# Second-layer recurrent attention: other PSUM banks, a smaller gate broadcast, output rows without a transposition back

## The diff under test

- The keys are turned into bank 3 (before: 0), the turned attention rows go to bank 0 (before: 6), the fills of a segment to banks 1, 0, 1 (before: 3, 0, 1); the waits move with them.
- The gate is spread by four products of 32 rows and 256 columns into two banks, in place of one of 128 rows and 512 columns. The gate is kept as odds, exp(beta), in `diag_gz`, and the values are multiplied by 1 - gate as they leave their bank, so GpSimd's multiplication by 1 - gate goes away.
- The output rows are made with the attention rows as the stationary operand, so the copy of `y_t` and its transposition go away.
- The keys are placed in the order of the queries, and the values' store to DRAM is four transfers in place of one.
- ScalarE places the attention rows after it has kept the fill of keys, no longer at the start of the segment; VectorE scales the output rows first.

```diff
+                        v.tensor_scalar(gate_e, gate_e, ODDS_TOP, None, ALU.min).then_inc(mo.gated, 1)
                         v.wait_ge(mo.gated, 3)
-                        v.reciprocal(gate_e, gate_e).then_inc(mo.gated, 1)
+                        v.tensor_scalar(one_less_gate[:], gate_e[:, 0:DK], 1.0, None, ALU.add).then_inc(mo.gated, 1)
...
-        LATER_BANKS = (3, 0, 1)
+        LATER_BANKS = (1, 0, 1)
+        K_TURNED, ATT_TURNED = 3, 0
...
-                    sp.dma_start(vd[b * TOK + f // 2 * P:b * TOK + (f // 2 + 1) * P, f % 2 * 512:(f % 2 + 1) * 512],
-                                 v_stage[:, i % 2, :]).then_inc(v_stored[i % 2], 16)
+                    heads = vd[(4 * b + f // 2) * P // T4:(4 * b + f // 2 + 1) * P // T4].rearrange("r (c u w) -> u r c w", u=T4, w=DK)
+                    for u in range(T4):
+                        sp.dma_start(heads[u, :, f % 2 * CH // 2:(f % 2 + 1) * CH // 2],
+                                     v_stage[u:P:T4, i % 2, :].rearrange("r (c w) -> r c w", w=DK)).then_inc(v_stored[i % 2], 16)
...
-                    heads = vd[m * SEG:(m + 1) * SEG].rearrange("(j g l u) (c w) -> g l (u c) j w", g=2, l=2, u=T4, w=DK)
+                    heads = vd[m * HEADS1:(m + 1) * HEADS1].rearrange("(j l g) (c w) -> g l c j w", g=2, l=2, w=DK)
...
-                        for h, halves in enumerate((tokens[:, :, 0:4:3, :], tokens[:, :, 1:3, :])):
+                        for h, halves in enumerate((tokens[:, :, 0:4:3, :], tokens[:, :, 2:0:-1, :])):
...
-                    if m and (m - 1) // NSEG < BATCH - 1:
-                        pe.wait_ge(a.kept_act, kept_by_act((m - 1) // NSEG + 1, A_SEGMENT * ((m - 1) % NSEG)))
...
                 def turn_k(m):
+                    pe.wait_ge(a.sdiff_done, m + 1)
                     if m:
                         pe.wait_ge(a.sk_done, m)
-                        pe.wait_ge(a.kept_act, kept_by_act((m - 1) // NSEG + 1, A_SEGMENT * ((m - 1) % NSEG) + 1)
-                                   if m - 1 < SEGMENTS - NSEG else 16 * BATCH)
-                    turn(k_t, m, 0, a.k_turned)
+                    turn(k_t, m, K_TURNED, a.k_turned)
 
                 def spread_gate(m):
 
                     pe.wait_ge(a.diag_done, rows_so_far(m))
-                    pe.wait_ge(a.kept_dve, min(FILLS + m + 1, FILLS * BATCH))
-                    pe.matmul(bank[1], half_ones[:], diag_gz[:].rearrange("p g v -> p (g v)"),
-                              start=True, stop=True).then_inc(a.gb_done, 1)
+                    if rows_so_far(m) > 1:
+                        pe.wait_ge(a.att_mem_done, rows_so_far(m) - 1)
+                    if m >= 3:
+                        pe.wait_ge(a.y_scaled, (m + 1) // 2 - 1)
+                    for q in range(4):
+                        rows_q = slice(q * 32, (q + 1) * 32)
+                        mm = pe.matmul(bank[6 + q % 2][HALVES[q // 2], 0:256], half_ones[rows_q, HALVES[q // 2]],
+                                       diag_gz[rows_q], start=True, stop=True)
+                    mm.then_inc(a.gb_done, 1)
...
                 def memory_rows(m):
                     pe.wait_ge(a.sq_done, rows_so_far(m))
                     pe.wait_ge(a.mem_g_done, rows_so_far(m))
-                    pe.wait_ge(a.att_t_done, 4 * m)
-                    if m >= 3:
-                        pe.wait_ge(a.y_scaled, (m + 1) // 2 - 1)
...
                 def turn_att(m):
-                    pe.wait_ge(a.att_done, m + 1)
+                    pe.wait_ge(a.dot_done, m + 1)
+                    pe.wait_ge(a.kept_act, kept_by_act((m + 1) // NSEG + 1, A_SEGMENT * ((m + 1) % NSEG) + 1)
+                               if m + 1 < SEGMENTS - NSEG else 16 * BATCH)
                     if m:
                         pe.wait_ge(a.att_t_done, 4 * m)
                     if has_memory(m):
+                        pe.wait_ge(a.att_done, rows_so_far(m))
                         pe.wait_ge(a.att_mem_done, rows_so_far(m))
                     for j in range(PAIRS):
-                        mm = pe.transpose(bank[6][:, j * P:(j + 1) * P],
+                        mm = pe.transpose(bank[ATT_TURNED][:, j * P:(j + 1) * P],
...
                     for c in range(CH // 2):
-                        mm = pe.matmul(bank[7][:, 0:P], wo_t[:, c, :],
-                                       att_t[:, i % 2, c].rearrange("p g (m w) -> p m g w", w=2 * T4),
+                        mm = pe.matmul(bank[7][:, 0:P], att_t[:, i % 2, c].rearrange("p m g u -> p (m g u)"), wo_t[:, c, :],
                                        start=(c == 0), stop=(c == CH // 2 - 1))
                     mm.then_inc(a.y_done, 1)
-
-                def turn_back(i):
-                    pe.wait_ge(a.y_t_done, i + 1)
-                    pe.transpose(bank[7][:, 0:P], y_t[:], ident[:]).then_inc(a.y_turned, 1)
...
                     turn_probs(m)
-                    if m >= 4 and m % 2 == 0:
-                        turn_back(m // 2 - 2)
                     if filling:
+                        if m:
+                            pe.wait_ge(a.kept_dve, FILLS + m)
                         fill(b + 1, A_SEGMENT * n)
                     if has_memory(m - 1):
                         memory_rows(m - 1)
                     new_memory(m)
                     if filling:
+                        if m >= 2:
+                            pe.wait_ge(a.att_t_done, 4 * (m - 1))
                         fill(b + 1, A_SEGMENT * n + 1)
                     if m + 1 < SEGMENTS:
                         scores(m + 1)
                     values(m)
                     if filling:
-                        pe.wait_ge(a.kept_dve, FILLS + m)
+                        pe.wait_ge(a.kept_act, kept_by_act(b + 1, A_SEGMENT * n))
                         fill(b + 1, A_SEGMENT * n + 2)
                     if m:
                         turn_att(m - 1)
...
-                    to = placed_keys(k_t[:, b % 2], f) if what == K else placed(q_t[:, b % 2], f)
+                    to = placed((q_t, k_t)[what][:, b % 2], f)
                     act.activation(to, chunked(fill_bank(b, p)), ACT.Copy).then_inc(a.kept_act, 1)
 
                 def place_att(m):
                     act.wait_ge(a.a_turned, m + 1)
                     if m >= 4:
                         act.wait_ge(a.y_done, m // 2 - 1)
-                    turned = bank[6].rearrange("p (m h c u) -> p m h c u", m=GH, h=2, u=T4)
+                    turned = bank[ATT_TURNED].rearrange("p (m h c u) -> p m h c u", m=GH, h=2, u=T4)
                     for g in range(2):
                         for h in range(2):
-                            act.activation(att_t[HALVES[h], m // 2 % 2, :, g, m % 2 * 32:m % 2 * 32 + 32].rearrange("p c (m u) -> p m c u", u=T4),
+                            act.activation(att_t[HALVES[h], m // 2 % 2, :, m % 2, g:HEADS1:2, :].rearrange("p c m u -> p m c u"),
                                            turned[HALVES[g], :, h], ACT.Copy).then_inc(a.att_t_done, 1)
-
-                def keep_y(i):
-                    act.wait_ge(a.y_done, i + 1)
-                    if i:
-                        act.wait_ge(a.y_turned, i)
-                    act.activation(y_t[:], bank[7][:, 0:P], ACT.Copy).then_inc(a.y_t_done, 1)
 
                 def exp_probs(m):
                     act.wait_ge(a.sdiff_done, m + 1)
...
                 for m in range(SEGMENTS):
                     b, n = m // NSEG, m % NSEG
                     filling = b + 1 < BATCH
-                    if m >= 2:
-                        place_att(m - 2)
-                    if m >= 4 and m % 2 == 0:
-                        keep_y(m // 2 - 2)
                     act.wait_ge(a.k_turned, m + 1)
                     if m:
                         act.wait_ge(a.dm_done, m)
-                    act.activation(sk[:].rearrange("p j c -> p (j c)"), bank[0], ACT.Relu, scale=-1.0).then_inc(a.neg_k_done, 1)
+                    act.activation(sk[:].rearrange("p j c -> p (j c)"), bank[K_TURNED], ACT.Relu, scale=-1.0).then_inc(a.neg_k_done, 1)
...
                         keep_fill(b + 1, A_SEGMENT * n)
+                    if m >= 2:
+                        place_att(m - 2)
...
-                    g.tensor_tensor(diag_gz[:], gate_diag[:], rz[:].unsqueeze(2).to_broadcast([P, GH, DK]),
+                    g.tensor_tensor(diag_gz[:], gate_diag[:], rz[:].unsqueeze(2).to_broadcast([P, GH, DK // 2]),
                                     ALU.mult).then_inc(a.diag_done, 1)
...
-                def gated(m):
+                def add_memory(m):
                     g.wait_ge(a.dot_done, m + 1)
-                    if m >= 2:
-                        g.wait_ge(a.a_turned, m - 1)
-                    g.tensor_tensor(att[:, m % 2], att_dot[:], one_less_gate[:], ALU.mult)\
-                     .then_inc(a.gated_done if has_memory(m) else a.att_done, 1)
...
-                        v.wait_ge(v_stored[i % 2], 16 * (i // 2))
```

(108 more changed lines are left out.)

## The computation

```python
def _L1_attn_ref(x, Wq, Wk, Wv, Wout, betas):
    H, DK, DV, SEG, D = (16, 64, 64, 64, 128)
    ...
    gate = jax.nn.sigmoid(betas)
    def step(carry, seg):
        mem, z = carry
        q, k, v = seg
        sq = jax.nn.elu(q) + 1.0
        sk = jax.nn.elu(k) + 1.0
        z = z + sk.sum(axis=-2, keepdims=True)
        scores = jnp.einsum('bhsd,bhtd->bhst', q, k) * scale
        att_dot = jnp.einsum('bhst,bhtv->bhsv', jax.nn.softmax(scores, axis=-1), v)
        att_mem = jnp.einsum('bhsd,bhdv->bhsv', sq, mem) / jnp.einsum('bhsd,bhdv->bhsv', sq, z)
        mem = mem + jnp.einsum('bhsd,bhsv->bhdv', sk, v)
        att = gate * att_mem + (1.0 - gate) * att_dot
        y = att.reshape(B, SEG, H * DV) @ Wout.T
        return ((mem, z), y)
    ...
# the whole: two layers of x = x + attention(layernorm(x)) * silu(ffn(layernorm(x)))
```

## The kernel as it stood

| | |
|---|---|
| median of 3 runs | 1486.23 us (1481.14 to 1498.04) |
| profiled execution | 1479.81 us, span 1478.1 us |
| busy over the span | PE 80%, DVE 62%, ACT 57%, POOL 26% |
| 930 to 1440 us (the segments with fills) | of 510 us: PE 467.1, DVE 382.2, ACT 357.9, POOL 184.2; granted clock 0.98 |
| 430 to 870 us (another stage) | of 440 us: PE 338.1; granted clock 0.83 |
| ACT `k_t<-ps` (L1480), 128x512 | 1051 ns each |
| PE `ps<-diag_gz,half_ones` (L1357) | 112 records, 616 ns each, 10.4 us idle before them |
| PE `ps<-ident,y_t` (L1423) | 32 records, 274 ns each |

### One profiled run, no edit

One profiled execution on the slowest core, in us unless ns is written; L12 is line 12 of the kernel. 1 busy time (PEld: TensorE's weight loads), 2 busy tenths in 40 slices (PEclk: granted clock), 3 DMA queues, 4 the chain that ended last, 5 costly groups with the idle time before them and its releaser, 6 DMA issues. The chain is left out here.

```text
span 1478.1 us, 35077 instructions
## 1 busy us (share of the span) xinstructions
PE 1183.1 (80%) x14065; PEld 718.6 (49%) x14065; DVE 910.7 (62%) x2165; ACT 837.3 (57%) x1361; POOL 386.5 (26%) x324
## 2 busy tenths in 40 slices
PE   6539896478687887878785489999999999999866
PEld 5327675123232333333233246666666666666655
DVE  6760231322777866677656527777777777777764
ACT  1204342277566766766661137677767676767663
POOL 3007001212313222131301003333333333333343
PEclk9999999599798998989895599999999999999998
DMA  9201211000000000000000013222222222222210
GB/s 272 69 2 46 66 33 31 1 1 14 9 6 14 0 13 7 6 12 2 14 6 8 0 64 83 63 63 63 63 63 63 63 63 64 63 63 63 63 35 7
DMA packets 120064, 60.64 MB, mean 41 GB/s; under 512 B 77577, under 2 KB 108659, under 8 KB 119921
## 3 DMA queue, kind: packets, MB, share of 16 engines
q1 hardware_dynamic: 117872, 54.92, 13.3%
q0 software_dynamic: 2048, 3.71, 0.9%
HBM read 33.53 MB, written 25.56 MB: 40 GB/s over the span
## 5 line engine op out<-in xcount | busy, mean ns | idle before, releaser
L963 ACT ACTIVATE probs<-ps 128x1024 f32<-128x1024 f32 x256 | 251.7, 1028 | 39.0 <-PE ps L803 38.4
L817 PE MATMUL ps<-probs,v_aug 128*32 128x512 f32 x1024 | 150.4, 662 | 0.7 <-ACT probs L963 0.7
L1559 POOL TENSOR_TENSOR att<-att,att_mem 128x512 f32<-128x512 f32 x56 | 71.3, 1274 | 245.3 <-DVE att_mem L1623 245.3
L803 PE MATMUL ps<-qk_t 32*128 32x512 f16 x512 | 99.5, 415 | 42.1 <-ACT probs L963 39.6
L1553 POOL TENSOR_TENSOR att<-att_dot,one_less_gate 128x512 f32<-128x512 f32 x64 | 83.8, 1310 | 130.9 <-DVE att_dot L1605 130.9
L803 PEld LDWEIGHTS ps<-qk_t 32*128 32x128 f16 x512 | 23.3, 92 | 184.5 <-ACT probs L963 108.1
L497 ACT ACTIVATE x<-ps,b_t 128x512 f32<-128x512 f32 (+2 forms) x88 | 50.3, 585 | 100.0 <-PE ps L443 98.7
L1500 ACT ACTIVATE prob<-prob 128x512 f32<-128x512 f32 x64 | 40.4, 631 | 116.6 <-DVE prob L1594 116.6
L1489 ACT ACTIVATE att_t<-ps 64x256 f32<-64x256 f32 x256 | 96.6, 377 | 16.6 <-PE ps L1408 11.8
L1480 ACT ACTIVATE k_t<-ps 128x512 f32<-128x512 f32 x64 | 67.1, 1048 | 31.0 <-PE ps L1321 30.6
L830 PE MATMUL ps<-wgu_t,xq_t 128*128 128x352 f32 x128 | 59.9, 602 | 23.1 <-DVE ffn_h L1062 21.2
(11 more groups left out here) (276 smaller groups left out, 2627.5 us busy)
## 6 DMA issues: line engine op xcount, KB each, us to landing
vd<-v_stage SPq DMA_DIRECT2D x64, 256.0 KB, 2.0
v_rows<-vd SPq DMA_DIRECT2D x256, 64.0 KB, 2.5
xs<-zeros SPq DMA_DIRECT2D x1, 2240.0 KB, 10.9
rows<-xs SPq DMA_DIRECT2D x7, 320.0 KB, 5.8
ys<-rows SPq DMA_DIRECT2D x7, 320.0 KB, 2.5
x<-in_L_attn_x SPq DMA_DIRECT2D x8, 256.0 KB, 4.7
x_b<-in_L_attn_x SPq DMA_DIRECT2D x8, 256.0 KB, 2.9
out<-x_all SPq DMA_DIRECT2D x32, 64.0 KB, 2.0
```

What stands on the lines that cost most here:

```text
L803: mm = pe.matmul(bank[2 * (m % 2) + k], qk_t[rows_j, g, 1, kb * P:(kb + 1) * P], qk_t[rows_j, g, 0, :], start=True, stop=True)
L817: mm = pe.matmul(bank[4][32 * j:32 * j + 32, :], v_aug[:, kb, g * HG + j, :], probs0[:, (m - 1 + j // 2) % 4, j % 2 * TOK:(j % 2 + 1) * TO ...
L963: act.activation(probs0[:, m % 4, :], ps[:, 2 * (m % 2):2 * (m % 2) + 2, :].rearrange("p a n -> p (a n)"), ACT.Exp, scale=SCALE0).then_inc ...
L1559: g.tensor_tensor(att[:, m % 2], att[:, m % 2], att_mem[:], ALU.add).then_inc(a.att_done, 1)
```

## Forecast, written ahead of the run

TensorE was taken to bound the loop while projections remain, busy 467.1 of 510 us. +27 us over some 54 segments, 4 to 6 us back at the end, perhaps 2 us for stores: 1506 us predicted, between 1474 and 1530 us.

## Measured

The edit cost 0.91% of the run time.

| | before | after |
|---|---|---|
| median | 1480.67 us (20 runs, 1471.3 to 1498.04) | 1493.41 us (20 runs, 1480.89 to 1500.33) |
| ratio | | 1.0091, 95% interval 1.0067 to 1.0114 |
| profiled execution | 1479.81 us | 1500.33 us, span 1498.6 us |

The account below looks back on a forecast made before the run.

Parts of the forecast that it names:

- The main cause: Query fill in bank 0 waits until ScalarE has placed the attention rows; TensorE stands still about 1.1 us in each segment.
- The gap: From key fill to query fill: TensorE's work 1.17 us, ScalarE's keeping and placing 2.2 to 2.3 us with the handover.
- The net in the segments with fills: New wait less savings: +0.5 us in each of some 54 segments, +27 us.
- The savings: Shorter gate's product, no transposition back, most waits for the values' bank gone from TensorE's path: about 0.6 us a segment.
- those for the values' bank: TensorE's waits for the values' bank, most of them expected to go, within the 0.6 us a segment.
- The gate's product: Four new products on separate parts of the array overlap: about 0.5 us, where the product takes 0.86 us now.
- The mis-sized term: Last eight segments, without fills, and the shorter preparation of the gate: give back some 4 to 6 us.
- What was called off the path: GpSimd's multiplication, the shorter key placement and the stores lie off TensorE's path.
- The finer stores: Ahead of the first segment: the values' finer stores may cost 2 us.
- The clock: TensorE's clock, 0.98 here and 0.83 in a less busy stage: a risk on the slow side.

## Afterwards

### Why the prediction was right, and where it missed

**The main cause.** The prediction said that the changed kernel would be slower because the fill of queries, now in the bank where the turned attention rows lie, has to wait until ScalarE has placed these rows, about 1.1 us in each of 54 segments. This is what happened, at the forecast size: TensorE stood still there 54 times for 57.9 us in all, 1.07 us each. With ScalarE's placing put back to the start of the segment, and nothing else changed, this wait was gone and the kernel took 1465.3 us instead of 1493.4; with only half of the rows placed, in the changed order, the wait was 14.2 us and the kernel took 1451.2 us. The measured slowing is this wait, less what the rest of the change saves. The late placing with the turned rows left in their old bank was not tried, so the wait is shown for the two together.

**The gap was read from the right rows.** TensorE's work between the two fills is 1.17 us, ScalarE's work in the same place was forecast as 2.2 to 2.3 us from the mean durations of the instructions before; the chain after shows 2.14 us. Adding up an engine's fixed order of work from one handover to the next was enough.

**The net in the segments with fills was somewhat too large.** 0.5 us more a segment was forecast, 27 us in all; measured were 21.9 us, 0.4 us a segment. The savings, forecast at 0.6 us a segment, were (57.9 - 21.9) / 54 = 0.67 us. TensorE's time other than waiting fell by 18.1 us, and its waits other than the new one by 17.9 us (57.9 new, 40.0 more in all): those for the values' bank ahead of the gate's product (10.3 us) vanished, and those for VectorE's `sk`, which stands behind the keys' exponential, fell from 11.1 to 2.7 us. The prediction named the first and left out the second. The savings were also not the same in each segment. The old waits had lain almost all in the segments without output rows (28 of 31 us), and there the savings paid for the new wait in full (240.3 us before, 240.1 after, for 28 of them); in those with output rows they paid little of it (268.3 and 290.4 us).

**The gate's product.** The four products were forecast at 0.5 us against 0.86 us of the single one. The next group starts 0.59 us after them, and the gap ahead of them grew from 0.44 us (start of the keys' turning to start of the product, where it did not wait for the values' bank) to 0.53 us, or 0.64 us in the segments in which output rows have to be scaled first. So the product saved 0.27 us, and the gap took back 0.09 to 0.20 us of it. They do overlap: four of 256 columns one after the other, at the pace of the single one (0.86 us for 512 columns), would take about 1.7 us, an estimate. The Trainium skill, "TensorEngine Tiling (Array Packing)", Key Properties, has separate tiles working in parallel; the trace agrees, with 0.59 us in place of 1.7. The same list of the Trainium skill says that a change of tiling mode drains the engine; no run here separates that from the 0.09 us more ahead of the products.

**The mis-sized term was the end.** The prediction gave the last eight segments and the shorter preparation of the gate together 4 to 6 us, and took nothing there from the new order. The part after the fills alone gave back 11.5 us (59.8 to 51.3 us over seven segments, and 26.6 to 23.6 us behind them). The same move that costs time in the segments with fills pays there: with no query fill to wait for the rows, the keys' exponential no longer stands behind 1.6 us of placing. With the placing put back early these parts took 57.9 and 26.8 us again, so 9.8 of the 11.5 us belong to it. This, with the smaller net above, is why the kernel ended 13 us or 0.9% slower, when slower by over 1% was held the likeliest (0.58, against 0.25 for within 1%).

**The distance between 1506 and 1493 us has two more sources.** The terms of the prediction add up to 24 us (27, less 5, and 2 for the stores), 1510 us from the median of three that it started from, 1486.2 us; it said 1506 without a reason for the 4 us. And that median lay 5.6 us above the 1480.7 us of 20 runs. The change itself was forecast at 20 to 24 us and measured at 12.7.

**What was called off the path.** GpSimd's multiplication was put off the path, and in the kernel before it was: without it the segments with fills took 506.5 us instead of 508.6. In the changed kernel a multiplication put back on spare tiles cost 8 us in the medians, of which the profiles place 3.9 us in the segments with fills and leave the rest open. So it was free where TensorE bound the loop, and not quite in the changed kernel, where TensorE then waited 18 us for two instructions of VectorE that had held it for under 1 us. The finer stores were forecast at 2 us, once, ahead of the first segment: the first segment's new memory waited 2.5 us for its values, where it was 0.7 us. These 1.8 us are part of the 21.9; in the other three kernels with the finer stores the wait was 1.2 to 2.6 us, and no run has the stores changed alone. The clock, named as a risk, did not fall in the loop: 0.99 from 900 to 1440 us, 0.98 before.

**What stays open.** About 2 us of the 13 lie ahead of the first segment or in the spread of the runs. The single profiles show first maxima from 883 to 893 us, also between kernels whose code up to there is the same, so the small systematic part can't be told from this.

### What to carry to other kernels

When a bank changes hands, add up the other engine's whole fixed order between the release of one user and the next, here 0.6 + 1.6 us of ScalarE against 1.17 us of TensorE, and compare it with the work of the waiting engine; work saved elsewhere in the loop shortens the loop and leaves this gap as it is. Where work is put in the order and which bank it holds are two choices, to be made together: the same move of ScalarE's placing lost 36.5 us where the next write to its bank came soon and gained 9.8 us where none did, so in a loop with two kinds of turns an order chosen for each is worth trying (no run here did). An instruction that nothing waits for can still slow another engine's work: VectorE's 0.68 us became 1.30 us beside one on GpSimd.

### What the runs showed of the hardware that was not expected

GpSimd and VectorE slowed each other where both read two operands from SBUF at once. Before, in a segment with fills, GpSimd began first and VectorE's instruction took twice its 0.68 us (timeline of the kernel before; start us, us, engine, line):

```profile
1201.66 0.68 DVE L1585 COPY v_stage<-ps 128x512 f32<-128x512 f32 x1
1201.83 1.26 POOL L1553 TENSOR_TENSOR att<-att_dot,one_less_gate 128x512 f32<-128x512 f32 x1 [1.10 <-DVE att_dot L1605]
1202.26 1.38 DVE L1668 SCALAR_TENSOR_TENSOR sq_t<-q_t,sq_t 128x512 f32<-128x512 f32 x1
...
1428.94 0.68 DVE L1668 SCALAR_TENSOR_TENSOR sq_t<-q_t,sq_t 128x512 f32<-128x512 f32 x1
1429.10 1.65 POOL L1553 TENSOR_TENSOR att<-att_dot,one_less_gate 128x512 f32<-128x512 f32 x1 [0.79 <-DVE att_dot L1605]
```

VectorE's copy out of a PSUM bank (L1585) lay beside the same GpSimd instruction for 0.51 us and kept its 0.68 us. After the fills VectorE's `sq_t` began first, kept its 0.68 us, and GpSimd's took 1.65 us instead of 1.26. The multiplication on spare tiles (1298 ns for `sq_t`) and its removal from the kernel before (689 ns) show that it is GpSimd and not the data. The Trainium skill, "SBUF — State Buffer", Who interferes with whom, says that a VectorE instruction with two SBUF inputs contends with a GpSimd instruction that reads SBUF, that one with at most one such input outside the two-port modes does not, and that the order of issue decides who is blocked. These five rows agree in who is slowed and who is not. They are somewhat short of the exclusive lock of which the Trainium skill speaks there: VectorE's ended 0.55 us (1203.64 - 1203.09) after GpSimd's by the profile, less than its own 0.68 us, though spans on GpSimd are rough.
